# Spectral attention: scores in 64-row tiles of two heads, keys in two masked blocks

### Which function is being tuned?

```python
def _attn_scores(t, qkv_w, qkv_b):
    Bw, Nt, C = t.shape
    qkv = (t @ qkv_w.T + qkv_b).reshape(Bw, Nt, 3, HEADS, HD)
    q, k, v = jnp.moveaxis(qkv, 2, 0)
    ...
    a = jnp.einsum('bhnd,bhmd->bhnm', q, k) * SCALE
    return (a, v)
x = _ln(x, norm1_w, norm1_b)
xw = x.reshape(B, H // WS, WS, W // WS, WS, C).transpose(0, 1, 3, 2, 4, 5).reshape(-1, N, C)
a, v = _attn_scores(xw, qkv_w, qkv_b)
a = jax.nn.softmax(a + bias[None], axis=-1)
out = jnp.einsum('bhnm,bhmd->bhnd', a, v).transpose(0, 2, 1, 3).reshape(Bw, N, C)
xf = jnp.fft.rfft(xw, axis=-2, norm='ortho')
xf = jnp.concatenate([xf.real, xf.imag], axis=-2)
af, vf = _attn_scores(xf, qkv_w, qkv_b)
af = jax.nn.softmax(af, axis=-1)
outf = jnp.einsum('bhnm,bhmd->bhnd', af, vf).transpose(0, 2, 1, 3).reshape(Bw, NF, C)
cf = outf[:, :NF // 2] + 1j * outf[:, NF // 2:]
xr = jnp.fft.irfft(cf, n=N, axis=-2, norm='ortho')
xa = (out + xr) @ proj_w.T + proj_b
```

### What does the change do?

The keys are written in two copies per half instead of four, by full-height copies whose scale and bias are zero on the rows that stay empty (`twos` is a 0/1 column pair: of every 64 rows the first or the last 32). The memset of kB goes. Each score matmul uses 64 rows of q and k, that is two heads, with half the columns; there are twice as many. The two row halves (t) go to different banks: for SPACE, t = 0 into s_ps and t = 1 into the unused ends of the f_ps banks, so VectorE adds the bias table in three instructions, and SPACE and FREQ wait for each other's readers. Heads of the spectral tiles lie in the order (t, c, u), which `turned_head` undoes.

```diff
--- before.py
+++ after.py
@@ -2628,7 +2628,7 @@
     return (ncol.astype(f), nrow.astype(f), hinv.reshape(P, 2 * SIDE).astype(f), winv.reshape(P, 2, 2 * SIDE).astype(f))
 
 
-def spectral_attention(nc, x, out, w_qkv, b_qkv, rpb, w_proj, b_proj, gain, bias, dft, idft, ident):
+def spectral_attention(nc, x, out, w_qkv, b_qkv, rpb, w_proj, b_proj, gain, bias, dft, idft, ident, twos):
 
 
     WS = 8
@@ -2684,7 +2684,9 @@
         rstd = sb("rstd", [P, 1])
         xT = sb("xT", [P, KC, ALL])
         qT = sb("qT", [P, 2, KC, ALL])
-        kB = sb("kB", [P, 2, KC, QH, ALL])
+        kB = sb("kB", [P, 2, KC, 2, ALL])
+        two_sb = sb("two", [P, 2])
+        bk_sb = sb("bk", [P, KC, 2])
         vT = sb("vT", [P, KC, ALL])
         vs = sb("vs", [WTOK, 2, 2, C])
         vf = sb("vf", [FT, 2, 2, C])
@@ -2728,7 +2730,7 @@
         o_taken = sem("o_taken")
         y_made = sem("y_made")
         y_taken = sem("y_taken")
-        WLOADS = 9 + 2 * WS
+        WLOADS = 10 + 2 * WS
 
         TURN, SPECTRA, QKV, VS, VF = 0, 1, 2, 8, 9
         G = 10
@@ -2738,6 +2740,17 @@
                                           (2, (4, 5, 6))) for j in js]
         ctx.callback(close_phase, nc, sems)
         block = ctx.enter_context(nc.Block())
+
+        def space_of(t, c):
+
+            if t == 0:
+                return s_ps[:, c * 2 * WTOK:(c + 1) * 2 * WTOK]
+            return f_ps[:, 1 - c, 4 * FT:4 * FT + 2 * WTOK]
+
+        def turned_head(h):
+
+            c, t, u = h // QH, h // 2 % 2, h % 2
+            return t * QH + c * 2 + u
 
         def soft_at(n, job, j):
 
@@ -2774,7 +2787,7 @@
             for dst, src in ((id_sb[:], ident), (wq_sb[:], w_qkv.rearrange("(k p) n -> p k n", p=P)),
                              (wp_sb[:], w_proj.rearrange("(k p) n -> p k n", p=P)), (bp_bc[:], row_bc(b_proj, P)),
                              (g_bc[:], row_bc(gain, P)), (b_bc[:], row_bc(bias, P)), (dft_sb[:], dft),
-                             (idft_sb[:], idft)):
+                             (idft_sb[:], idft), (two_sb[:], twos)):
                 sp.dma_start(dst, src).then_inc(w_ready, 16)
             with nc.allow_non_contiguous_dma(reason="bias columns"):
                 sp.dma_start(bq_sb[:], cols(b_qkv)).then_inc(w_ready, 16)
@@ -2799,9 +2812,8 @@
 
         @block.gpsimd
         def _(pool):
-            pool.memset(kB[:], 0.0).then_inc(zeroed, 1)
             pool.memset(half[:], -0.5).then_inc(zeroed, 1)
-            pool.wait_ge(zeroed, 2)
+            pool.wait_ge(zeroed, 1)
             pool.wait_ge(w_ready, 16 * WLOADS)
 
             def first(n, k, i):
@@ -2836,7 +2848,9 @@
             src = bass.AP(rows[:].tensor, top * HEADS, [[RUN, P], [1, HEADS], [-TABLE * HEADS, WS], [-HEADS, WS]])
             v.tensor_copy(rel[:].rearrange("p h (i j) -> p h i j", i=WS), src).then_inc(made, 1)
             v.tensor_scalar(bqs_sb[:], bq_sb[:, 0:2], scale, None, ALU.mult).then_inc(made, 1)
-            v.wait_ge(made, 2)
+            for c in range(KC):
+                v.tensor_scalar(bk_sb[:, c], two_sb[:], bq_sb[:, 2 + c:3 + c], None, ALU.mult).then_inc(made, 1)
+            v.wait_ge(made, 4)
             cut(v, wq_high[:], wq_sb[:]).then_inc(cut_made, 1)
             v.wait_ge(cut_made, 1)
             rest(v, wq_low[:], wq_sb[:], wq_high[:]).then_inc(x_split, 1)
@@ -2880,8 +2894,11 @@
                 if job == SPACE:
 
                     wait(v, p_made, (n - 1) * 4 + 2)
-                    v.tensor_tensor(a.rearrange("p h m -> p (h m)"), s_ps[:], rel[:].rearrange("p h m -> p (h m)"),
-                                    ALU.add).then_inc(soft, 1)
+                    flat, lean = [b.rearrange("p (c t u) m -> p c t (u m)", c=KC, t=2) for b in (a, rel[:])]
+                    v.tensor_tensor(flat[:, :, 0], s_ps[:, 0:KC * 2 * WTOK].rearrange("p (c e) -> p c e", c=KC), lean[:, :, 0], ALU.add)
+                    for c in range(KC):
+                        ins = v.tensor_tensor(flat[:, c, 1], space_of(1, c), lean[:, c, 1], ALU.add)
+                    ins.then_inc(soft, 1)
                     seen(n, job, 1)
                     v.tensor_reduce(m, a, AX.X, ALU.max).then_inc(soft, 1)
                     seen(n, job, 2)
@@ -2940,8 +2957,7 @@
         @block.scalar
         def _(act):
             act.wait_ge(w_ready, 16 * WLOADS)
-            act.wait_ge(zeroed, 2)
-            act.wait_ge(made, 2)
+            act.wait_ge(made, 4)
 
             def g_bank(n, j):
 
@@ -2961,9 +2977,8 @@
                 if j < 2:
                     act.activation(qT[:, k, c], src, ACT.Identity, bias=bqs_sb[:, j:j + 1], scale=scale).then_inc(g_taken, 1)
                 elif j < 4:
-                    for h in range(QH):
-                        a, b = h * HD, h * HD + HD
-                        ins = act.activation(kB[a:b, k, c, h], src[a:b], ACT.Identity, bias=bq_sb[a:b, j:j + 1])
+                    for u in range(2):
+                        ins = act.activation(kB[:, k, c, u], src, ACT.Identity, bias=bk_sb[:, c, u:u + 1], scale=two_sb[:, u:u + 1])
                     ins.then_inc(g_taken, 1)
                 else:
                     act.activation(vT[:, c], src, ACT.Identity, bias=bq_sb[:, j:j + 1]).then_inc(g_taken, 1)
@@ -3074,19 +3089,23 @@
 
                     pe.wait_ge(g_taken, n * G + QKV + 4)
                     wait(pe, soft, soft_at(n - 1, SPACE, 1))
+                    wait(pe, soft, soft_at(n - 1, 2, 2))
                     hold(pe, pe_passed)
-                    for w in range(2):
-                        for c in range(KC):
-                            a = w * WTOK
-                            ins = pe.matmul(s_ps[a:a + WTOK, c * QH * WTOK:(c + 1) * QH * WTOK], qT[:, k, c, a:a + WTOK],
-                                            kB[:, k, c, :, a:a + WTOK], start=True, stop=True)
+                    for c in range(KC):
+                        for w in range(2):
+                            for t in range(2):
+                                a, rows = w * WTOK, slice(t * P // 2, (t + 1) * P // 2)
+                                ins = pe.matmul(space_of(t, c)[a:a + WTOK], qT[rows, k, c, a:a + WTOK],
+                                                kB[rows, k, c, :, a:a + WTOK], start=True, stop=True, skip_group_check=True)
                 else:
 
-                    wait(pe, soft, soft_at(n, 1, 2) if job == 2 else soft_at(n - 1, 2, 2))
+                    wait(pe, soft, soft_at(n, 1, 2) if job == 2 else soft_at(n, SPACE, 1))
+                    hold(pe, pe_passed)
                     for c in range(KC):
-                        a = P + (job - 1) * FT
-                        ins = pe.matmul(f_ps[0:FT, c, 0:QH * FT], qT[:, k, c, a:a + FT], kB[:, k, c, :, a:a + FT],
-                                        start=True, stop=True)
+                        for t in range(2):
+                            a, rows = P + (job - 1) * FT, slice(t * P // 2, (t + 1) * P // 2)
+                            ins = pe.matmul(f_ps[0:FT, t, c * 2 * FT:(c + 1) * 2 * FT], qT[rows, k, c, a:a + FT],
+                                            kB[rows, k, c, :, a:a + FT], start=True, stop=True, skip_group_check=True)
                 ins.then_inc(scored, 1)
 
             def turn_p(n):
@@ -3104,7 +3123,7 @@
                 pe.wait_ge(soft, soft_at(n, FREQ[w], 6))
                 wait(pe, p_taken, n * 4 + w + 1)
                 for h in range(HEADS):
-                    ins = pe.matmul(p_ps[0:FT, w, h * WTOK:(h + 1) * WTOK], sf[:, w, h], idft_sb[:], start=True, stop=True)
+                    ins = pe.matmul(p_ps[0:FT, w, h * WTOK:(h + 1) * WTOK], sf[:, w, turned_head(h)], idft_sb[:], start=True, stop=True)
                 ins.then_inc(p_made, 1)
 
             def weigh(n, k):
@@ -3222,7 +3241,7 @@
     fourier_mix(nc, two, three, one, l2["w1"], l2["b1"], l2["w2"], l2["b2"], [a[f"image_dft{i}"] for i in range(4)], ident)
 
     spectral_attention(nc, one, two, l3["qkv_w"], l3["qkv_b"], l3["rpb_table"], l3["proj_w"], l3["proj_b"], l3["norm1_w"],
-                       l3["norm1_b"], a["window_dft"], a["window_idft"], ident)
+                       l3["norm1_b"], a["window_dft"], a["window_idft"], ident, a["twos"])
     mlp(nc, "m3", two, out, l3["fc1_w"], l3["fc1_b"], l3["fc2_w"], l3["fc2_b"], ident, EPS,
         ln_in=(l3["norm2_w"], l3["norm2_b"]), windows=True)
 
@@ -3248,6 +3267,7 @@
 
     given["ident"] = np.eye(P, dtype=np.float32)
     given["places"] = places()
+    given["twos"] = np.tile(np.repeat(np.eye(2, dtype=np.float32), P // 4, axis=0), (2, 1))
     given["halves"] = np.tile(np.repeat(np.eye(2, dtype=np.float32), GC, axis=0), (P // (2 * GC), 1))
     given["masks"] = swin_masks()
     given["window_dft"], given["window_idft"] = window_dft()
```

### What does the profiler show before the change?

The page is one execution under the profiler, slowest core; times in us unless marked ns, Lnnn a source line. Parts: engine busy times, 40 slices in busy tenths (PEclk is TensorE's granted clock), DMA queues, the critical chain, the costliest instruction groups (busy, mean ns, idle before and its releaser), DMA issues. The chain is left out here.

```text
span 7441.0 us, 179712 instructions
## 1 busy us (share of the span) xinstructions
PE 5384.7 (72%) x66770; PEld 4298.9 (58%) x66770; DVE 4685.3 (63%) x9867; ACT 3111.1 (42%) x6093; POOL 2067.7 (28%) x1846
## 2 busy tenths in 40 slices
PE   5773454454555757777779978466888888887999
PEld 3442343343443434444469976345777777776999
DVE  4776877777774755555556653135666666765666
ACT  2333444343441235555522222015666666663222
POOL 2545766666662311010111110001111111111111
PEclk7886777777777989999989998688999999998999
DMA  4223444444442210000011112641000000001111
GB/s 99 78 86 99 137 140 139 141 141 136 140 141 82 92 36 26 22 26 22 22 42 42 44 41 43 122 86 43 15 15 16 15 15 16 16 15 35 41 43 37
DMA packets 415951, 473.29 MB, mean 64 GB/s; under 512 B 233236, under 2 KB 370617, under 8 KB 405067
## 3 DMA queue, kind: packets, MB, share of 16 engines
q1 hardware_dynamic: 381835, 429.08, 21.5%
q10 hardware_dynamic: 33536, 36.98, 1.7%
HBM read 297.07 MB, written 181.69 MB: 64 GB/s over the span
## 5 line engine op out<-in xcount | busy, mean ns | idle before, releaser
L1189 PE MATMUL sa_y_ps<-sa_band,sa_v 64*32 64x112 f32 x25088 | 669.8, 370 | 835.4 <-DMA sa_band<-sheets 730.3
L810 POOL TENSOR_TENSOR sa_part<-sa_hat,sa_hatm 112x400 f32<-112x400 f32 x1008 | 1055.4, 1084 | 492.5 <-DVE sa_hatm L972 492.5
L1189 PEld LDWEIGHTS sa_y_ps<-sa_band,sa_v 64*32 64x32 f32 x25088 | 560.1, 126 | 939.7 <-issue 924.9
L1578 ACT ACTIVATE m_hT<-m_hp,m_b 128x448 f32<-128x448 f32 x504 | 320.4, 636 | 752.0 <-PE m_hp L102 539.6
L983 DVE TENSOR_TENSOR sa_wt_ps<-sa_wt_ps,sa_part 112x400 f32<-112x400 f32 x1008 | 581.2, 577 | 74.8 <-ACT sa_wt_ps L1114 49.0
L100 PE MATMUL m_yp<-m_w_high,m_h_high 128*112 128x256 f32 x1792 | 506.1, 282 | 0.0
L101 PE MATMUL m_yp<-m_w_low,m_h_high 128*112 128x256 f32 x1792 | 502.0, 280 | 0.0
L102 PE MATMUL m_yp<-m_w_high,m_h_low 128*112 128x256 f32 x1792 | 501.9, 280 | 0.0
L100 PE MATMUL sp_g_ps<-sp_x_high,sp_wq_high 128*128 128x260 f32 x1176 | 403.9, 343 | 122.0 <-ACT sp_kB L2966 107.4
L2809 POOL TENSOR_TENSOR sp_rstd<-sp_mv,sp_half 128x1 f32<-128x1 f32 x98 | 54.0, 551 | 1294.5 <-DVE sp_mv L2859 1294.5
L2966 ACT ACTIVATE sp_kB<-sp_g_ps,sp_bq 32x260 f32<-32x260 f32 x784 | 366.7, 468 | 31.5 <-PE sp_g_ps L102 24.0
(11 more groups left out here) (249 smaller groups left out, 14440.2 us busy)
## 6 DMA issues: line engine op xcount, KB each, us to landing
sa_band<-sheets SPq DMA_DIRECT2D x448, 154.0 KB, 3.2
sheets<-sa_wt SPq DMA_DIRECT2D x224, 171.5 KB
sa_band<-sheets SPq DMA_DIRECT2D x224, 112.0 KB, 3.0
m_xt<-one SPq DMA_DIRECT2D x56, 448.0 KB
two<-m_yo SPq DMA_DIRECT2D x56, 448.0 KB
sa_band<-sheets SPq DMA_DIRECT2D x224, 98.0 KB, 3.1
om<-fr_oms SPq DMA_DIRECT2D x14, 1512.0 KB, 6.9
sa_om<-om ACTq DMA_DIRECT2D x107, 189.0 KB, 5.4
```

The lines of the kernel that those rows point to most:

```text
L810: pool.tensor_tensor(part[:, two, k].rearrange("p s (t g) -> p s t g", g=GROUPS), gx.to_broadcast(shape), gy.to_broadcast(shape), ALU.mult ...
L1189: ins = pe.matmul(to[:, c], v_sb[rows, (q + dx) % RING, group * GC:(group + 2) * GC], band[rows, q % 2, :, at:at + 2].rearrange("p y g -> ...
L1578: nc.scalar.activation(hT[:, c], hp[:, (k * HC + c) % 4, 0:MT], ACT.Gelu, bias=b1_sb[:, c:c + 1]).then_inc(h_ready, 1)
```

### What were the times without the change?

| what | value |
|---|---|
| median of three runs | 7435.2 us |
| profiled execution, its own time / its span | 7442.63 us / 7441.0 us |
| busy over the span: PE, PE weight loads | 5384.7 us (72%), 4298.9 us (58%) |
| busy over the span: DVE, ACT, POOL | 4685.3 us (63%), 3111.1 us (42%), 2067.7 us (28%) |
| spectral attention, first and last key copy begin at | 5064.9 us, 6755.4 us |

### What happened to the run time?

The edit saved 2.9% of the run time.

The kernel takes 7218.62 us (median of 4 runs, 7210.24 to 7224.18) against 7435.56 us before: 217 us less, a ratio of 0.9707 with a 95% interval of 0.969 to 0.9724. The forecast was 7230 us.

A forecast was written before the change was run, and what follows sets the result against it. TensorE's order of work was taken to set the pace of the spectral attention's 17.4 us pair; 1.06 + 0.58 + 0.55 - 0.1 = 2.1 us, times 98 pairs, 205 us, gave 7230 us, range 7170 to 7320.

The forecast's parts named there:

- wait for the keys: TensorE's wait for ScalarE's key copies in spectral attention, 1.06 us per pair, all of it taken as gain.
- scores and VectorE's longer add: Score matmuls of a pair: 0.58 us gained for space, 0.55 for one spectral tile, less 0.1 for VectorE's add.
- the row halves overlap and halve the score tiles: Twice as many score matmuls with half the columns overlap on separate row halves, halving 1.17 us space, 2.19 us spectral.
- this busy time would come off the pair: TensorE's order sets the pace, so 0.58 us of space and 0.55 us of one spectral tile shorten the pair.
- The first spectral tile: The spectral score tile whose halved TensorE time was counted as gain, 0.55 us per pair.
- The space tile's 0.58 us: Space scores keep TensorE 1.17 us per pair; halving by overlap was to gain 0.58 us.
- the second spectral tile would bring nothing: Its 0.55 us gain counted as lost, because TensorE then waits for VectorE's softmax, where it already waits 34.2 us.
- VectorE's add grows by 0.25 us: Three instructions replace one of 692 ns: 0.25 us more, mostly hidden under inverse transforms and value transposes.
- the score tiles gain whatever the copies do: Score gains of 0.58 and 0.55 us per pair were simply added to the copies' 1.06 us.
- The price of slower: Row halves do not overlap, smaller matmuls cost as before: 3.36 us more against 1.06, about 7660 us; slower 0.04.

### Why was the prediction right, and where its terms were off?

The kernel went from 7435.6 to 7218.6 us, and 7230 us was forecast, but by a sum in which two errors met: the keys were worth 1.70 us per pair, not 1.06, and the scores 0.50, not 1.03. That the two nearly cancelled is luck. **The main cause is the faster writing of the keys.** With the copies changed alone (every score matmul of its old size, half of the scores left out of the result) the kernel took 7264.6 us, 165 us less than the kernel before, timed beside it at 7429.4. The copies give two things: TensorE no longer waits for the keys, and its clock no longer falls. The score tiles bring the rest, some 50 us, and only on top of the copies: with the scores changed alone the kernel took 7465.7 us, 36 us more than the kernel before.

Per pair of windows, from the mean pair of the kernel before (17.39 us), its pair between falls of the clock (16.97), the mean pair with the copies alone (15.69) and that of the changed kernel (15.19):

| term | forecast | measured |
|---|---|---|
| wait for the keys | 1.06 us | 16.97 - 15.69 = 1.28 us |
| granted clock | not in the sum | 17.39 - 16.97 = 0.42 us |
| scores and VectorE's longer add | 0.58 + 0.55 - 0.1 = 1.03 us | 15.69 - 15.19 = 0.50 us |
| sum | 2.1 us | 2.20 us |

- **That all of the wait for the keys would go:** right. Eight ScalarE writes of 32 partitions kept ScalarE 355.5/95 = 3.74 us per pair; four of 128 partitions take 192.3/94 = 2.05 us, though each lasts 564 ns and not the 468 ns that the forecast took over. The wait was undersized, 1.06 us where its removal gave 1.28: the idle time is counted from the modelled end of the matmul ahead. From the inverse transform to the next query-key-value product passed 2.23 us before (5865.48 to 5867.71) and 0.97 us after (5806.05 to 5807.02), 1.26 us less.
- **That the row halves overlap and halve the score tiles:** the overlap is real. With every score matmul put on the same row half the kernel took 7300.7 us instead of 7218.6, and a spectral matmul instruction kept TensorE 139 ns instead of 84. The Trainium skill, in TensorEngine Tiling (Array Packing), Key Properties, says that different tiles can load weights and multiply in parallel; the trace agrees, with the space tile at 0.66 us where it was 1.17.
- **That this busy time would come off the pair:** here the forecast failed. The first spectral tile was to bring 0.55 us. Follow TensorE from the value transposes to the weighing of the values (line 3124 before, 3143 after), around that tile. Before, then after (timeline, start and duration in us):

```profile
...
5870.65 1.04 PE L3068 MATMUL sp_g_ps<-sp_id,sp_vT 128*64 128x128 f32 x8
...
5871.53 1.05 PE L3088 MATMUL sp_f_ps<-sp_kB,sp_qT 128*66 128x264 f32 x4
...
5872.42 0.38 PE L3043 MATMUL sp_g_ps<-sp_id,sp_xn 128*128 128x128 f32 x2
...
5873.18 0.65 PE L3124 MATMUL sp_o_ps<-sp_pT,sp_vs 64*32 64x64 f32 x32
```

```profile
...
5809.53 1.04 PE L3083 MATMUL sp_g_ps<-sp_id,sp_vT 128*64 128x128 f32 x8
...
5810.50 0.67 PE L3107 MATMUL sp_f_ps<-sp_kB,sp_qT 64*66 64x132 f32 x8
...
5811.10 0.44 PE L3058 MATMUL sp_g_ps<-sp_id,sp_xn 128*128 128x128 f32 x2
...
5811.98 0.65 PE L3143 MATMUL sp_o_ps<-sp_pT,sp_vs 64*32 64x64 f32 x32
```

  The tile is 0.38 us shorter, but the stretch went only from 2.53 to 2.45 us: 0.08 us. The neighbours pay: weight loads that ran under the matmul ahead now start later, 0.20 us before the tile (18.4 us in 94 pairs) and 0.18 us behind it (16.6 us). The same waits stand there when every score matmul is put on one row half (16.6 and 15.0 us in 85 pairs), and not with the copies changed alone. The Trainium skill, in TensorEngine Tiling (Array Packing), Key Properties, says that a change of the tiling mode drains TensorE; the traces agree as far as these waits stand at the edges between 64-row and 128-row matmuls, but no run shows that a drain is what the loads wait for. The space tile's 0.58 us came nearer: from the last query-key-value product to the inverse transform behind it, 1.93 us (5867.71 to 5869.64) became 1.50 (5807.02 to 5808.52), 0.43 us.
- **That the second spectral tile would bring nothing:** right, but not by the wait that was named. The forecast had its gain end in TensorE's wait for VectorE's softmax. That wait did grow from 0.36 to 0.73 us per pair, but with the copies changed alone, where the score tiles are as before, it is 66.1/90 = 0.73 us too. The tile's saving went at its own edges. From the last query-key-value product ahead of it to the first behind it TensorE took 0.81 us in both kernels, though the tile's busy time fell from 1.05 to 0.67 us. Before, then after:

```profile
...
5876.49 0.28 PE L102 MATMUL sp_g_ps<-sp_x_high,sp_wq_low 128*128 128x260 f32 x1
5876.60 1.05 PE L3088 MATMUL sp_f_ps<-sp_kB,sp_qT 128*66 128x264 f32 x4
5877.30 0.48 PE L100 MATMUL sp_g_ps<-sp_x_high,sp_wq_high 128*128 128x260 f32 x1
```

```profile
...
5800.09 0.28 PE L102 MATMUL sp_g_ps<-sp_x_high,sp_wq_low 128*128 128x260 f32 x1
5800.30 0.67 PE L3107 MATMUL sp_f_ps<-sp_kB,sp_qT 64*66 64x132 f32 x8
5800.90 0.39 PE L100 MATMUL sp_g_ps<-sp_x_high,sp_wq_high 128*128 128x260 f32 x1
```

- **That VectorE's add grows by 0.25 us:** near. Three instructions take (39.9 + 45.0)/94 = 0.90 us per pair where one took 0.69. What of it reaches the pair (0.1 us in the sum) no run separates.
- **That the score tiles gain whatever the copies do:** the forecast added the terms, and they do not add. With the scores changed alone TensorE still waited 76.4/80 = 0.96 us per pair for the keys, and the clock fell 48 times in the stage instead of nine, the short fall at its start counted: at the full clock a pair took 16.38 us, on average 17.74 us. Whether the tiles' shorter time or their 64 rows made the falls more frequent, no run separates.
- **The clock:** left out of the sum, though the row on which the forecast read the engines' busy times showed it at 0.97. The falls go from 1.00 to 0.50, and in the kernel before all eight begin within 0.6 us of the start of the wait for the keys. Two matmuls of no use, put into that wait, brought the kernel before from 7439.4 to 7395.3 us and the kernel with the scores alone from 7465.7 to 7336.1 us, each with the clock at 1.00. The Trainium skill, in TensorE: Matmul & The Clock Gate, Part 1, says that the gate gives half or full rate and nothing between; the stretches here agree, with 0.50 and 1.00 and mixed values only where a stretch holds a change.
- **The price of slower:** the fear that the row halves would not overlap is answered. Without the overlap, and with the copies changed, a pair took 16.06 us, still 1.33 us less than before, and each smaller spectral instruction kept TensorE 139 ns where the larger one took 208.0/762 = 273 ns. The way to slower that exists was another one: the new scores without the new copies.

### What carries over to other kernels?

Before adding up gains on a loop whose TensorE waits once per turn, look at the granted clock in short stretches around that wait: here it cost another 0.42 us per turn, and faster tiles beside a wait that stayed made the kernel slower. Narrow row tiles should be priced by the stretch from the work ahead to the work behind, not by the tile's busy time, since the edges took most of a 0.38 us saving at one tile and all of it at another. Two small runs that each make one half of a change tell which half carries it.

### What was not expected?

- Work added to the kernel before made it faster: two matmuls, together 1.08 us of TensorE's time per pair, in the wait for the keys, and 7439.4 us became 7395.3.
- A ScalarE copy of 128 x 260 elements whose scale is a column of data took 564 ns; with a constant scale (the values, vT) one of the same size took 478 ns in the same stretch:

```profile
...
L2984 ACT ACTIVATE sp_vT<-sp_g_ps,sp_bq 128x260 f32<-128x260 f32 x188 | 89.8, 478 | 16.5 <-PE sp_g_ps L102 16.5
```

- The eight falls of the clock in the kernel before came one in eleven or twelve pairs, though every pair had the same wait. Why just there stays open; that the falls go when the wait is filled or removed is shown.
